# First graph of a graph-network kernel: rows rounded and summed block by block, turned input in its own bank, fewer idle products, call sequences laid out anew

## What was changed

For the first graph alone, VectorE rounds the normed rows one block at a time (`first_rows_high`) and takes what is left (`first_rows_low`), with semaphores of their own, and `neighbours` starts on a block when its pair is there. The first graph's turned rows go into the bank `R` in place of `X`, so `neighbours` waits no longer for the copies; `from_state` into `R` waits for them. `busy` has 12 products in place of 24. Then the sequences of calls of all engines are laid out anew, for the start, for `full(i)` and for the end: `neighbours(0)` goes ahead of `make_wi(0)`, VectorE does biases and the first mask later, and in the middle a few calls trade places. The arithmetic on the data is the same.

```diff
+            def first_rows_high(c):
+                dve.wait_ge(h0_done, c + 1)
+                dve.tensor_copy(nat_hi[0][:, c], h0[:, c]).then_inc(first_hi_done, 1)
+            def first_rows_low(c):
+                dve.wait_ge(first_hi_done, c + 1)
+                dve.tensor_tensor(nat_lo[0][:, c], h0[:, c], nat_hi[0][:, c].bitcast(F32),
+                                  ALU.subtract).then_inc(first_lo_done, 1)
...
-                    act.copy(hT[0][:], X[:]).then_inc(hT0_done, 1)
+                    act.copy(hT[0][:], (R if i == 0 else X)[:]).then_inc(hT0_done, 1)
...
-                    act.copy(hT_hi[0][:], X[:]).then_inc(hi_done[0], 1)
+                    act.copy(hT_hi[0][:], (R if i == 0 else X)[:]).then_inc(hi_done[0], 1)
...
 # VectorE, start
             x_mean(0, 0)
             first_offset()
             adjacency(0, 0)
-            biases()
-            natural_high0(0, 0)
+            first_rows_high(0)
+            first_rows_high(1)
+            first_rows_low(0)
+            first_rows_low(1)
             whh_high()
-            natural_low0(0, 0)
-            mask(0, 0)
-            attention_vectors()
+            first_rows_high(2)
+            first_rows_high(3)
+            first_rows_low(2)
+            first_rows_low(3)
             whh_low()
             state_low(0, 0, 0)
+            attention_vectors()
             x_stats(1, 1)
+            biases()
+            neighbours_low(0, 0, 0)
             wi_low(0)
-            neighbours_low(0, 0, 0)
-            x_mean(1, 1)
+            mask(0, 0)
             mask(1, 1)
-            x_stats(2, 2)
             reset(0, 0, 0)
             before_tanh(0, 0, 0)
             keep(0, 0, 0)
+            x_mean(1, 1)
             renew(0, 0, 0)
             new_state(0, 0, 0)
...
 # ScalarE, start
             first_state_high(0, 0)
+            neighbours_high(0, 0, 0)
             wi_high(0)
-            wi_high(1)
-            neighbours_high(0, 0, 0)
             own_candidate(0, 0, 0)
             reset_gate(0, 0, 0)
             update_gate(0, 0, 0)
+            wi_high(1)
             candidate(0, 0, 0)
...
 # TensorE
-                for _ in range(24):
+                for _ in range(12):
                     pe.matmul(IN[:, 0:P], ident[:], ident[:], start=True, stop=True)
...
-                    if s == 0:
-                        pe.wait_ge(nat_lo_done[0], i + 1)
+                    if i == 0:
+                        pe.wait_ge(A_done, 1)
+                    elif s == 0:
+                        pe.wait_ge(nat_lo_done[0], i)
                         pe.wait_ge(A_done, i + 1)
                         pe.wait_ge(hT0_done, i + 1)
                         pe.wait_ge(hi_done[0], i + 1)
                     else:
                         pe.wait_ge(nat_lo_done[s], i - (s - 1))
                     for c in range(C):
+                        if i == 0:
+                            pe.wait_ge(first_lo_done, c + 1)
...
+                    if i == 0 and acc is R:
+                        pe.wait_ge(hT0_done, 1)
...
-                        mm = pe.transpose(X[:, c * P:(c + 1) * P], h0[:, c], ident[:])
+                        mm = pe.transpose((R if i == 0 else X)[:, c * P:(c + 1) * P], h0[:, c], ident[:])
...
             busy()
             turn_input(0, 0)
             make_wa()
+            neighbours(0, 0, 0)
             make_wi(0)
-            make_wi(1)
-            neighbours(0, 0, 0)
             from_state(0, 0, 0, Z)
...
-            make_wi(2)
+            make_wi(1)
+            make_wa_rows()
             idle(1, 1, 11)
             turn_state(1, 1, 1)
+            make_wi(2)
...
 # TensorE, full(i)
                 turn_state(i, i % RING, 1)
+                from_neighbours(i, i % RING, 2, R)
+                turn_prob(i, i % RING, 0)
                 turn_result(i, i % RING)
-                from_neighbours(i, i % RING, 2, R)
                 from_neighbours(i, i % RING, 2, IN)
-                turn_prob(i, i % RING, 0)
                 neighbours(i, i % RING, 1)
...
                 project(i, i % RING)
+                neighbour_terms(i + 1, (i + 1) % RING)
                 neighbours(i + 1, (i + 1) % RING, 2)
-                neighbour_terms(i + 1, (i + 1) % RING)
```

More of the change, by code:

```diff
@@ L338, in _ @@
             norm_scale(1, 1)
+            natural_low0(1, 1)
             norm_scale(2, 2)
-            natural_low0(1, 1)
             state_low(1, 1, 2)
             state_low(1, 1, 1)
+            natural_low0(2, 2)
             norm_scale(3, 3)
-            natural_low0(2, 2)
-            natural_low0(3, 3)
             state_low(2, 2, 2)
             state_low(2, 2, 1)
+            scale2(3, 3)
+            natural_low0(3, 3)
             norm_scale(4, 0)
-            scale2(3, 3)
             weighted(3, 3)
+            normed2_low(3, 3)
             state_low(3, 3, 2)
             natural_low0(4, 0)
-            normed2_low(3, 3)
             state_low(3, 3, 1)
+            scale2(4, 0)
             state_low(4, 0, 0)
-            scale2(4, 0)
             norm_scale(5, 1)
@@ L359, in _ @@
             state_low(4, 0, 2)
+            natural_low0(5, 1)
+            normed2_low(4, 0)
             state_low(4, 0, 1)
-            natural_low0(5, 1)
+            state_low(5, 1, 0)
             scale2(5, 1)
-            normed2_low(4, 0)
-            state_low(5, 1, 0)
+            weighted(5, 1)
+            normed2_low(5, 1)
             norm_scale(6, 2)
-            weighted(5, 1)
             state_low(5, 1, 2)
-            normed2_low(5, 1)
             natural_low0(6, 2)
@@ L558, in full @@
                 update_gate(i, i % RING, 2)
+                turned_prob(i, i % RING, 0)
                 neighbours_high(i, i % RING, 1)
                 candidate(i, i % RING, 2)
-                turned_prob(i, i % RING, 0)
                 turned_prob(i, i % RING, 1)
+                own_candidate(i, i % RING, 1)
+                first_state_high(i, i % RING)
+                first_state(i, i % RING)
+                reset_gate(i, i % RING, 1)
                 exps(i, i % RING, 2)
[L564 to L567, removed]
+                exps(i, i % RING, 3)
                 update_gate(i, i % RING, 1)
-                exps(i, i % RING, 3)
                 neighbours_high(i, i % RING, 0)
@@ L594, in _ @@
             update_gate(0, 0, 0)
+            wi_high(1)
             candidate(0, 0, 0)
+            natural_high(1, 1, 1)
+            wi_high(2)
             normed(1, 1)
-            wi_high(2)
-            natural_high(1, 1, 1)
+            neighbours_high(1, 1, 1)
             natural_high0(1, 1)
-            neighbours_high(1, 1, 1)
             own_candidate(1, 1, 1)
+            reset_gate(1, 1, 1)
+            first_state(1, 1)
             first_state_high(1, 1)
-            first_state(1, 1)
-            reset_gate(1, 1, 1)
             update_gate(1, 1, 1)
@@ L614, in _ @@
             neighbours_high(2, 2, 2)
+            normed(2, 2)
             own_candidate(2, 2, 2)
+            natural_high(2, 2, 1)
             state_high(1, 1, 1)
-            natural_high(2, 2, 1)
+            update_gate(2, 2, 2)
             reset_gate(2, 2, 2)
-            update_gate(2, 2, 2)
             neighbours_high(2, 2, 1)
             candidate(2, 2, 2)
+            first_state(2, 2)
             own_candidate(2, 2, 1)
-            first_state(2, 2)
             first_state_high(2, 2)
@@ L628, in _ @@
             candidate(2, 2, 1)
-            normed(3, 3)
+            natural_high(2, 2, 2)
             own_candidate(2, 2, 0)
-            natural_high(2, 2, 2)
             update_gate(2, 2, 0)
@@ L635, in _ @@
             candidate(2, 2, 0)
+            normed(3, 3)
             natural_high(3, 3, 1)
+            update_gate(3, 3, 2)
             own_candidate(3, 3, 2)
             reset_gate(3, 3, 2)
-            update_gate(3, 3, 2)
             neighbours_high(3, 3, 1)
@@ L666, in _ @@
             leaky(4, 0, 3)
+            exps(4, 0, 0)
+            exps(4, 0, 1)
             candidate(4, 0, 2)
             neighbours_high(4, 0, 1)
-            exps(4, 0, 0)
-            exps(4, 0, 1)
+            exps(4, 0, 2)
+            turned_prob(4, 0, 0)
+            turned_prob(4, 0, 1)
             own_candidate(4, 0, 1)
             first_state_high(4, 0)
-            turned_prob(4, 0, 0)
             first_state(4, 0)
             reset_gate(4, 0, 1)
-            exps(4, 0, 2)
             exps(4, 0, 3)
-            turned_prob(4, 0, 1)
+            update_gate(4, 0, 1)
             turned_prob(4, 0, 2)
-            update_gate(4, 0, 1)
             normed2(4, 0)
@@ L683, in _ @@
             candidate(4, 0, 1)
+            own_candidate(4, 0, 0)
             neighbours_high(4, 0, 0)
             normed(5, 1)
-            own_candidate(4, 0, 0)
+            normed2_high(4, 0)
+            weighted_sum(4, 0)
             natural_high(4, 0, 2)
+            reset_gate(4, 0, 0)
             state_high(4, 0, 2)
-            reset_gate(4, 0, 0)
```

(267 more changed lines are left out.)

125 lines of the change are left out of this document (60 added, 65 removed).

## What the kernel has to compute

```python
h = relu(layernorm(x))                     # x: (16, 512, 128), adj: (16, 512, 512)
A = (adj != 0)
for i in range(3):
    m = h @ weight[i]
    aggr = einsum('bst,bsd->btd', A, m)
    h = gru_cell(aggr, h, w_ih, w_hh, b_ih, b_hh)
x = x + h
h = relu(layernorm(x)) @ W.T
e = leaky_relu((h @ a1)[:, :, None] + (h @ a2)[:, None, :])
x = x + softmax(where(adj > 0, e, -9e15)) @ h
```

## Where the time went without the edit

| what | value |
|---|---|
| time, median of 3 runs | 448.55 us (448.28 to 449.24) |
| the profiled execution's own time | 448.83 us |
| its span in the profile | 447.0 us |
| PE busy | 435.0 us, 97% of the span |
| DVE busy | 411.4 us, 92% |
| ACT busy | 369.9 us, 83% |
| POOL busy | 191.6 us, 43% |
| PE's share of the chain that ended last | 88% |

### Profiler output for the unedited kernel

The page is one execution under the profiler, slowest core; times in us unless marked ns, Lnnn a source line. Parts: engine busy times, 40 slices in busy tenths (PEclk is TensorE's granted clock), DMA queues, the critical chain, the costliest instruction groups (busy, mean ns, idle before and its releaser), DMA issues.

```text
span 447.0 us, 7383 instructions
## 1 busy us (share of the span) xinstructions
PE 435.0 (97%) x2280; PEld 358.4 (80%) x2280; DVE 411.4 (92%) x967; ACT 369.9 (83%) x743; POOL 191.6 (43%) x187
## 2 busy tenths in 40 slices
PE   8999999999999999999999999999999999999975
PEld 8778777778888888888888888888888788777765
DVE  5898898999999999999999999999999999899964
ACT  3666758798889899998989989898989988798882
POOL 1244244351662726547372744646263615334110
PEclk9999999999999999999999999999999999999999
DMA  8320030030301103030300303030123000000001
GB/s 321 121 95 0 2 117 2 0 120 0 144 23 57 62 26 118 25 117 26 110 10 26 117 23 119 24 120 23 35 85 102 41 1 24 1 23 5 21 23 49
DMA packets 7672, 26.37 MB, mean 59 GB/s; under 512 B 849, under 2 KB 1361, under 8 KB 5585
## 3 DMA queue, kind: packets, MB, share of 16 engines
q1 hardware_dynamic: 7632, 25.90, 15.9%
HBM read 21.70 MB, written 4.19 MB: 58 GB/s over the span
## 4 chain that ended last, share of the span: by engine, by line
PE 88%; DVE 7%; ACT 2%; issue 2%; POOL 0%; DVEq 0%; POOLq 0%
PE X L1528 19%; PE G L1648 5%; PE Z L1512 5%; PE Z L1514 5%; PE Z L1513 5%; PE R L1512 5%; PE R L1514 4%; PE R L1513 4%; PE G L1512 3%; PE G L1514 3%; PE X L1580 3%; PE G L1513 3%; PE IN L1512 2%; PE IN L1514 2%; PE G L1668 2%; PE IN L1513 2%
## 5 line engine op out<-in xcount | busy, mean ns | idle before, releaser
L297 POOL TENSOR_TENSOR hT_lo<-hT,hT_hi 128x512 fp32r<-128x512 f32 x43 | 58.4, 1358 | 136.5 <-ACT hT_hi L433 72.0
L1528 PE MATMUL X<-A_ring,nat_hi 128*128 128x512 f32 x192 | 77.7, 405 | 0.5 <-DVE nat_lo L985 0.5
L1528 PE MATMUL X<-A_ring,nat_lo 128*128 128x512 f32 x192 | 75.4, 393 | 0.0
L315 POOL TENSOR_TENSOR y<-h2n,wa 128x1024 f32<-128x1024 f32 x14 | 36.6, 2613 | 26.6 <-ACT h2n L489 26.6
L1528 PEld LDWEIGHTS X<-A_ring,nat_hi 128*128 128x128 f32 x192 | 36.1, 188 | 10.2 <-DVE nat_lo L985 2.8
L445 ACT CAST agg_hi<-X 128x512 fp32r<-128x512 f32 x48 | 28.1, 586 | 17.6 <-PE X L1528 17.2
L1528 PEld LDWEIGHTS X<-A_ring,nat_lo 128*128 128x128 f32 x192 | 36.1, 188 | 7.2
L527 ACT ACTIVATE e_mid<-e_mid,nmax 128x512 f32<-128x512 f32 x56 | 41.1, 740 | 0.0
L479 ACT ACTIVATE IN<-IN,outer_in 128x512 f32<-128x512 f32 x48 | 32.1, 669 | 9.1 <-DVE IN L1008 9.0
L1106 DVE TENSOR_TENSOR probT_lo<-G,probT_hi 128x512 fp32r<-128x512 f32 x56 | 37.6, 680 | 0.7 <-ACT probT_hi L537 0.5
L473 ACT ACTIVATE tz<-Z,bias 128x512 f32<-128x512 f32 x48 | 33.4, 696 | 4.5 <-PE Z L1514 4.3
(11 more groups left out here) (167 smaller groups left out, 1279.6 us busy)
## 6 DMA issues: line engine op xcount, KB each, us to landing
adj_raw<-in_adj SPq DMA_DIRECT2D x16, 1024.0 KB, 4.9
x_ring<-in_x SPq DMA_DIRECT2D x16, 256.0 KB, 2.6
out_x<-out_sb SPq DMA_DIRECT2D x8, 256.0 KB, 2.0
out_x<-inner_in SPq DMA_DIRECT2D x7, 256.0 KB, 2.0
inner_in<-in_inner SPq DMA_DIRECT2D x1, 384.0 KB, 6.0
outer_in<-in_outer SPq DMA_DIRECT2D x1, 325.0 KB, 5.5
out_x<-inner_in SPq DMA_DIRECT2D x4, 64.0 KB, 1.8
```

Source lines behind the costliest of these rows:

```text
L297: pool.tensor_tensor(hT_lo[s][:], hT[s][:], hT_hi[s][:].bitcast(F32), ALU.subtract).then_inc(lo_done[s], 1)
L315: pool.tensor_tensor(y[:], h2n[:].rearrange("p c (o d) -> p c o d", o=1).broadcast_to([P, C, 2, D]), wa[:].rearrange("p (o t) d -> p o t d ...
L1528: mm = pe.matmul(X[:], part[s][:, c], A_ring[:, (k - s) % RING, c], start=(c == 0 and part is nat_hi), stop=(c == C - 1 and part is nat_lo))
```

## Expected

The prediction took TensorE's products to bound the kernel from 64 to 380 us, so only the start could move: 448.55 - 1.8 = 446.8 us, with nothing added for middle and end; range 445.0 to 448.9 us.

## Measured

The kernel now needs 3.2% more time.

The changed kernel takes 463.8 us (462.76 to 464.02, 4 runs) against 448.65 us for the kernel before in the same comparison: a ratio of 1.0323, 95% interval 1.0304 to 1.0341. It is 15 us slower. Executions of one kernel also differ by about 1.1 us with the mean granted clock: the changed kernel took 462.76 us at 0.999 and 463.68 to 464.02 us at 0.996.

What follows compares the result with a forecast made beforehand.

Steps and rivals of the forecast that it cites:

- the middle can win 1 us and lose as much: 64 to 380 us, TensorE busy 314.96 of 316 us: new sequences win at most 1 us or lose as much; nothing added.
- The start: Kernel's first microseconds: 12 idle products free TensorE near 6 us, first sum ends near 10 us; 1.8 us won.
- The rival's first half: First sum and gates: TensorE, idle about 6 to 7 us, keeps its slow pace, giving back 1.8 us; slower: chance 0.15.
- The rival's second half: Middle: each iteration gets a new wait of 0.15 us, on the way to 449.8 us; slower: chance 0.15.
- The end: Last part of the kernel, after the middle: no gain or loss expected, nothing added.

## Review

### Why the prediction was wrong: a swap in the middle that it priced at nothing

The prediction was 446.8 us, from 445.0 to 448.9 us; the changed kernel took 463.8 us, 15 us more than before. The main cause is a collision of VectorE and GpSimd in each of 8 middle iterations, worth 14.4 us: one VectorE instruction takes 2.51 us in place of 0.68 us.

**The step that failed: the middle can win 1 us and lose as much.** The prediction gave the new order of the middle at most 1 us either way and then put it at nothing. TensorE's 314.96 busy us of 316 were read as a bound that holds whatever the others do. They only say that in the old order each operand came in time, not by how much. After the change TensorE is busy for 301.5 us of the same 316. The cause is one swap in VectorE's middle sequence: `offset2`, which makes the small tile `off`, went ahead of `before_tanh` of layer 1; the excerpt of the diff leaves it out. From `off`, ScalarE makes `h2n` and GpSimd then `y`, 2.05 us after `off`. From `off`, VectorE itself comes to `kept` (of `tz` and `hT`, both in SBUF) after 1.88 us in the old order, after 2.48 us in the new one. So before, `kept` went first by 0.17 us, and now `y` goes first by 0.43 us, and `kept` does nearly nothing until `y` is over: 2.51 in place of 0.68 us, once in each of 8 iterations. The new state comes late, TensorE waits 1.6 us for it each time, and an iteration takes 27.85 us in place of 25.63 us.

This was shown from both sides. With only that swap undone the changed kernel took 444.9 us; with only that swap made, the kernel before took 464.6 us, with the collision in 7 of the 8 iterations. With all of the new order kept and `y` told to wait for `kept`, the changed kernel took 448.8 us. The medians make this 15.0 of 18.9 us; between executions at a mean granted clock of 0.998 or more (462.76, 448.4 and 444.9 us) it is 14.4 of 17.9 us. With `y` written by a memset, which reads nothing and leaves the attention terms out, `kept` took 0.68 us though the two overlapped, and the kernel 448.2 us.

The Trainium skill states this on the page "SBUF — State Buffer", section "Who interferes with whom": "A DVE instruction with two SBUF inputs contends with a GpSimd instruction that reads SBUF, not with one that only writes it". The traces here agree on each half: two SBUF inputs against a reading product 2.51 us, against a memset 0.68 us. The section "SBUF: two separate sides" of that page says that whichever of the two starts first gets the pair of ports that they share for its whole instruction. Here too, `y` first costs `kept` 1.83 us, `kept` first lengthens `y` from 2.40 to 2.78 us.

What the swap costs besides, 3.5 us (448.4 against 444.9 us at that clock), goes with VectorE's wait for `rstd`: 0.93 us per iteration, with `before_tanh` behind the wait, against 0.32 us with `before_tanh` ahead of it. An iteration takes 26.05 us in place of 25.59 us, 3.7 us in 8. That this wait alone makes it is argued from the trace, not tested by itself. Together, 14.4 + 3.5 us for the swap, less 4.0 us that the rest of the change wins, and 1.1 us that go with the clock, make the 15 us.

**The start: right in kind, too small.** The prediction gave the start 1.8 us, from 12 idle products in place of 24 and from rows rounded block by block, with the first reset at 15.5 us in place of 17.28 us. It began at 14.70 us, and the first new state came 2.3 us earlier. Its reading that the idle products held TensorE is borne out: 24 of them again, with the swap undone, cost 1.9 us (446.8 against 444.9 us). The last block's low half was ready at 9.2 us where 9.4 us was said. The first sum took 1.98 us for 8 products, from 8.56 us, and was not held up by VectorE, for which the prediction let it wait; it ended at 10.5 us where 10 us was said.

**The rival's first half did not happen.** It feared that TensorE, idle before the first rows, would keep the slow pace of the first products. It did stand idle for 0.8 us, yet the eight products of the first sum took 1.98 us against 1.86 us before, at a granted clock of 1.00 both times. The rival's second half, a new loss in each middle iteration, did happen, but at 2.2 us and not at the 0.15 us that it was given.

**The end: nothing was added.** In the profiled execution of the changed kernel 1.2 us were lost behind the last new state, where the granted clock was 0.50 to 0.76 for 4 us. Apart from that the lead grows a little after the start. With the swap undone the new state is 2.3 us ahead of the kernel before at the first, 3.0 us at the 16th and 4.0 us at the 48th. Which calls of the first and last iterations do that was not tested; it is why that kernel gains 4 us and not 2.3 us. With 24 idle products in it, its first new state is only 0.3 us ahead and its last 1.9 us.

### What to carry to other kernels

A sequence in which VectorE reads two SBUF tensors near the time at which GpSimd starts a long reading instruction is a race, and an engine that is busy for 99% of the time does not protect from it: look for the margin between the two starts (0.17 us here) before moving any call that feeds one of them, and look for instructions whose maximum lies far above their median. Where the order can't be made safe, let the long instruction whose end holds nobody up wait on the short one; here one such wait was worth 14.4 us. When a loop body's order is laid out anew together with a local change, measure the two apart.

### What the runs showed of the hardware

- GpSimd's power for the second norm (`rstd`, 128x4) takes 2.00 to 2.02 us in the 8 middle iterations of the changed kernel, where it begins 0.1 us after VectorE's mask (1.22 us), and 1.03 or 1.04 us in the 8 iterations in which no mask runs beside it. In the kernel before it takes 2.11 us in the 7 iterations in which the two begin together, and 1.35 us in the one in which it begins 0.09 us ahead of the mask. This fits a lock held by the mask, too. It is what VectorE then waits for at `off`, and no run moved the mask away.
- The slow pace of TensorE's first products does not end at the same time in each execution. With 24 of them they took 8.44, 7.76 and 8.51 us in three profiled executions, with 12 of them 4.67, 4.90, 5.49 and 4.62 us in four, with a granted clock of 1.00. With 24 of them, and the same calls at the start, the first new state came at 20.14 us in one execution and at 19.46 us in another.
